# Conditional residual with adapters: first adapter and samples from a row of indices, x of slot 0 behind four chunks, last slot outside the loops

## The edit

- The adapters' indices are also loaded as one row on one partition; ACT's queue issues the two loads with one index per partition. DVE finds the first adapter as the row's minimum, and slot 0's two samples as the first two places that hold it, ahead of the counts of PE.
- x of slot 0 is loaded and turned behind four chunks, not six. PE turns chunk 0 before it gathers the table. The matmuls of y's table and the w0 work of DVE and ACT change their place among the chunks.
- SP loads x of slot 1 once the table's move to a row has landed, no longer once DVE has worked on that row.
- The loop bodies are shifted by one slot: the last slot has code of its own. In it PE does y's first half after four of the eight tiles of z's second half, and DVE turns no further x. SP stores y of the slot before.

```diff
-        TURN_ORDER = [0, 1, 2, 3, 4, 5, X0, 6, 7]
+        TURN_ORDER = [0, 1, 2, 3, X0, 4, 5, 6, 7]
-        FOR_FIRST_HALF = 7
+        FOR_FIRST_HALF = 5
 ...
@@ SyncE
-                sp.dma_start(ids_i[:, 0:1], adapter_ids...).then_inc(ids_loaded, 16)
-                sp.dma_start(ids_i[:, 1:2], cond_ids...).then_inc(ids_loaded, 16)
+            sp.dma_start(ids_row_i, adapter_ids.rearrange("(u b) -> u b", u=1)).then_inc(ids_row_loaded, 16)
 ...
-            for c in range(6):
+            for c in range(4):
                 load_first(c)
             sp.wait_ge(samples_made, 1)
 ...
-            for c in range(6, CHUNKS_PER_GROUP):
+            for c in range(4, CHUNKS_PER_GROUP):
                 load_first(c)
-            sp.wait_ge(table_ready, 1)
+            sp.wait_ge(table_moved, 16)
 ...
             load_x(1, 1)
+            sp.wait_ge(table_ready, 1)
             sp.wait_ge(groups_ready, 1)
 ...
-            store_last(sp, 0, pairs_past)
+            store_y(sp, 2 * pairs_past, 0)
+            store_last(sp, 0, pairs_past, sample, stores)
@@ TensorE
-            slot(0, 1, 0, second=True)
             with pe.Fori(0, pairs_past) as i:
-                slot(i + 1, 0, 2 * i + 1)
-                slot(i + 1, 1, 2 * i + 2)
-            def y_last(pair):
-                pe.wait_ge(y_made, PER_Y * (2 * pairs_past + 1))
-                sum_y(2 * pairs_past + 1, pair)
+                _, stores, buf = slot(i, 1, 2 * i)
+                second_half(1, stores, buf)
+                _, stores, buf = slot(i + 1, 0, 2 * i + 1)
+                second_half(0, stores, buf)
+            s, stores, buf = slot(pairs_past, 1, 2 * pairs_past)
+            def last_half(pair):
+                sum_z(1, 1, buf, pair, range(0, KT // 2))
+                pe.wait_ge(y_made, PER_Y * (2 * pairs_past) + (2 + MADE_AHEAD))
+                sum_y(s, pair, (0,))
+                sum_z(1, 1, buf, pair, range(KT // 2, KT))
+                pe.wait_ge(y_made, PER_Y * (2 * pairs_past) + (PER_Y + MADE_AHEAD))
+                sum_y(s, pair, (1,))
@@ ScalarE
+                act.dma_start(ids_i[:, 0:1], adapter_ids...).then_inc(ids_loaded, 16)
+                act.dma_start(ids_i[:, 1:2], cond_ids...).then_inc(ids_loaded, 16)
             act.wait_ge(consts_made, CONSTS)
-            act.wait_ge(w0_with_1, 1)
-            nc.scalar.activation(w0_all[:, :, 0], w0_nat, ACT.Copy).then_inc(w0_hi_made, 1)
+            nc.scalar.activation(warmed[:], ones[:, 0:1], ACT.Copy)
 ...
+            def last_half(pair):
+                across(s, 1, 0, pair)
+                keep_z_hi(s, 1, 1)
+                across(s, 1, 1, pair)
@@ VectorE
+            dve.wait_ge(ids_row_loaded, 16)
+            row_link(nc.vector.tensor_copy(ids_row, ids_row_i))
+            row_link(nc.vector.tensor_scalar(wrap_row, ids_row_i, 0.0, float(NAD), ALU.is_lt, ALU.mult))
+            row_linked()
+            row_link(nc.vector.tensor_tensor(wrapped_row, ids_row, wrap_row, ALU.add))
+            row_linked()
+            row_link(nc.vector.tensor_scalar(clipped_row, wrapped_row, 0.0, float(NAD - 1), ALU.max, ALU.min))
+            row_linked()
+            row_link(nc.vector.tensor_reduce(first_id[:], clipped_row, AX_X, ALU.min))
             dve.wait_ge(ids_loaded, 32)
+            for f, n in ((0, NAD), (1, NCOND)):
+                nc.vector.tensor_scalar(wrap[:, f:f + 1], ids_i[:, f:f + 1], 0.0, float(n), ALU.is_lt, ALU.mult)
+            row_linked()
+            nc.vector.tensor_copy(first_row[:], first_id[:]).then_inc(first_known, 1)
 ...
+            nc.vector.tensor_scalar(first_samples_i[:], places[:], 2.0 * B, None, ALU.add).then_inc(samples_made, 1)
             dve.wait_ge(counted, 1)
 ...
+            def last_half(pair):
+                add(s, 1, 0, pair)
+                keep_z_lo(s, 1, 1)
+                add(s, 1, 1, pair)
```

More of the change, by code:

```diff
@@ L94, in conditional_residual_kernel @@
         X0 = "x of slot 0"
-        TURN_ORDER = [0, 1, 2, 3, 4, 5, X0, 6, 7]
+        TURN_ORDER = [0, 1, 2, 3, X0, 4, 5, 6, 7]
         TURN_OF = {what: i for i, what in enumerate(TURN_ORDER)}
-        FOR_FIRST_HALF = 7
+        FOR_FIRST_HALF = 5
         ids_i = sb("ids_i", [P, 2], I32)
         ids = sb("ids", [P, 2])
+        ids_row_i = x_in[1][0:1, 0:B].bitcast(I32)
+        ids_row, wrap_row, wrapped_row, clipped_row, place_row, of_first, after_one = [
+            x_in[1][0:1, k * B:(k + 1) * B] for k in range(1, 8)]
+        first_id = sb("first_id", [1, 1])
+        places = sb("places", [1, 2])
+        second_place = sb("second_place", [1, 1])
+        one_again = sb("one_again", [1, 1])
+        warmed = sb("warmed", [P, 1])
         wrap = sb("wrap", [P, 2])
@@ L146, in conditional_residual_kernel @@
         firsts_ps, seconds_ps = z_ps[0][:, P:P + 5], z_ps[1][:, P:P + 5]
+        ids_row_loaded = sem("ids_row_loaded")
+        row_step = sem("row_step")
         ids_loaded = sem("ids_loaded")
@@ L209, in look, with look_first_stores @@
             return values
+        def look_first_stores(eng):
+            return eng.value_load(table_i[0:1, STORES:STORES + 1], min_val=0, max_val=2)
         def look_pairs_past(eng):
@@ L234, in of_chunk, with store_y, store, store_last @@
                 :, :, bass.ds((k % CHUNKS_PER_GROUP) * BLOCK, BLOCK)]
-        def store_last(eng, k, pairs_past):
-            s = 2 * pairs_past + 1
-            *samples, stores = look(eng, s, SAMPLE_A, SAMPLE_B, STORES)
+        def store_y(eng, s, h):
+            a, b, stores = look(eng, s, SAMPLE_A, SAMPLE_B, STORES)
+            def store(sample, lo):
+                eng.dma_start(out_rows[bass.ds(sample * C, C), :], y[h][lo:lo + C, :]).then_inc(y_stored[h], 16)
+            with eng.If(stores > 1):
+                eng.wait_ge(y_made, PER_Y * s + PER_Y + MADE_AHEAD)
+                store(a, 0)
+                store(b, C)
+            with eng.Else():
+                with eng.If(stores > 0):
+                    eng.wait_ge(y_made, PER_Y * s + PER_Y + MADE_AHEAD)
+                    store(a, 0)
+                    eng.sem_inc(y_stored[h], 16)
+                with eng.Else():
+                    eng.wait_ge(y_made, PER_Y * s + PER_Y + MADE_AHEAD)
+                    eng.sem_inc(y_stored[h], 32)
+        def store_last(eng, k, pairs_past, sample, stores):
             rows = slice(k * C, (k + 1) * C)
-            to = out_rows[bass.ds(samples[k] * C, C), :]
+            to = out_rows[bass.ds(sample * C, C), :]
             with eng.If(stores > k):
                 for n in range(NH):
-                    eng.wait_ge(y_made, PER_Y * (2 * pairs_past + 1) + 2 * n + 1 + k)
+                    eng.wait_ge(y_made, PER_Y * (2 * pairs_past + 1) + (2 * n + 1 + k + MADE_AHEAD))
                     eng.dma_start(to[:, n * HALF:(n + 1) * HALF], y[1][rows, n * HALF:(n + 1) * HALF]
@@ L252, in conditional_residual_kernel @@
         CONSTS = 7
-        MEMBER_STEP = 5
+        MEMBER_STEP = 6
         @block.gpsimd
@@ L359, in _ @@
                 sp.sem_inc(y_stored[h], STORED_AHEAD)
-            with nc.allow_non_contiguous_dma(reason="one index per partition"):
-                sp.dma_start(ids_i[:, 0:1], adapter_ids.rearrange("(b u) -> b u", u=1)).then_inc(ids_loaded, 16)
-                sp.dma_start(ids_i[:, 1:2], cond_ids.rearrange("(b u) -> b u", u=1)).then_inc(ids_loaded, 16)
+            sp.dma_start(ids_row_i, adapter_ids.rearrange("(u b) -> u b", u=1)).then_inc(ids_row_loaded, 16)
+            with nc.allow_non_contiguous_dma(reason="rows of one condition"):
                 for lo in (0, C):
@@ L483, in for_both, with sum_z @@
                     work(False)
-            def sum_z(h, n, buf, pair):
-                for t in range(KT):
+            def sum_z(h, n, buf, pair, tiles=range(KT)):
+                for t in tiles:
                     whi = w_hi[:, bass.ds(buf, 1), t, n * HALF:(n + 1) * HALF].rearrange("p a o -> p (a o)")
@@ L496, in sum_z, with sum_y @@
                         mm = nc.tensor.matmul(to, xt_lo[h][:, t, :], whi, start=False, stop=last)
-                mm.then_inc(z_summed, 1)
-            def sum_y(s, pair):
-                for n in range(NH):
+                if last:
+                    mm.then_inc(z_summed, 1)
+            def sum_y(s, pair, halves=range(NH)):
+                for n in halves:
                     for k in range(2):
@@ L507, in sum_y, with slot @@
                         mm.then_inc(y_summed, 1)
-            def slot(j, h, before, second=False):
+            def slot(j, h, before):
                 s = 2 * j + h
@@ L521, in y_before @@
                 def y_before(pair):
-                    if not second:
-                        pe.wait_ge(y_made, PER_Y * before)
+                    pe.wait_ge(y_made, PER_Y * before + MADE_AHEAD)
                     sum_y(before, pair)
@@ L527, in slot, with second_half @@
                 for_both(stores_before, y_before)
+                return s, stores, buf
```

(156 more changed lines are left out.)

38 lines of the change are left out of this document (8 added, 30 removed).

## What the kernel has to compute

```python
# x: [128, 64, 1024] f32; itok_B_0_15, itok_B_3_7: [128] int32
# L0_cond_weights: [16, 64, 64]; L1_cond_weight: [8, 1024, 1024]
def cond(x, weights, condition):
    return jnp.einsum('bct,bcd->bdt', x, weights[condition])
def adapter(x, weight, adapter_ids):
    return jnp.einsum('bsi,boi->bso', x, weight[adapter_ids])
x = x + cond(x, L0_cond_weights, itok_B_0_15)
x = x + adapter(x, L1_cond_weight, itok_B_3_7)
```

## Baseline

| what | value |
|---|---|
| time, median of 3 runs | 804.54 us (803.55 to 805.41) |
| the profiled execution | 806.59 us |
| its span, first to last instruction | 804.9 us |
| mean granted TensorE clock | 0.997 |
| PE busy | 781.7 us (97%) |
| DVE busy | 593.2 us (74%) |
| ACT busy | 457.9 us (57%) |
| POOL busy | 249.6 us (31%) |
| first matmul of z begins | 29.33 us |
| last matmul of z begins | 794.57 us, 0.40 us long |
| one matmul behind another in z | 0.23 us |

### Its profile

The page is one execution under the profiler, slowest core; times in us unless marked ns, Lnnn a source line. Parts: engine busy times, 40 slices in busy tenths (PEclk is TensorE's granted clock), DMA queues, the critical chain, the costliest instruction groups (busy, mean ns, idle before and its releaser), DMA issues.

```text
span 804.9 us, 19306 instructions
## 1 busy us (share of the span) xinstructions
PE 781.7 (97%) x3448; PEld 645.3 (80%) x3449; DVE 593.2 (74%) x700; ACT 457.9 (57%) x771; POOL 249.6 (31%) x156
## 2 busy tenths in 40 slices
PE   4899999999999999999999999999999999999995
PEld 4778788888888888888888888888888888888884
DVE  6668988778887677788876788887576756765665
ACT  2446657565665465656655576565554554555554
POOL 1224453235434202354341233543122122112210
PEclk9999999999999999999999999999999999999998
DMA  6434553444343324443432445433332233233223
GB/s 194 121 104 127 150 147 106 134 136 148 118 125 104 92 64 135 138 143 112 136 104 82 129 121 151 143 99 97 104 96 75 77 104 100 62 99 104 75 82 78
DMA packets 73953, 90.89 MB, mean 113 GB/s; under 512 B 13780, under 2 KB 64468, under 8 KB 73940
## 3 DMA queue, kind: packets, MB, share of 16 engines
q1 hardware_dynamic: 63616, 57.45, 23.7%
q10 hardware_dynamic: 10324, 33.30, 14.9%
HBM read 57.15 MB, written 33.55 MB: 113 GB/s over the span
## 4 chain that ended last, share of the span: by engine, by line
PE 89%; DMA 4%; SPq 3%; issue 2%; DVE 1%; ACTq 0%; DVEq 0%; POOL 0%; ACT 0%; POOLq 0%
PE first_ps L493 14%; PE first_ps L494 14%; PE z_ps L493 14%; PE z_ps L494 14%; PE z_ps L496 13%; PE first_ps L496 13%; PE y_ps L505 7%; DMA w_nat<-in_L_cond_weight_dram 2%; DMA y<-in_L_cond_weight_dram 1%; SPq L398 1%; SPq L415 1%; SPq L206 0%; SPq L373 0%; DVE w_turned L803 0%; DMA ids_i<-in_itok_B_dram 0%
## 5 line engine op out<-in xcount | busy, mean ns | idle before, releaser
L316 POOL TENSOR_TENSOR xt_lo<-x_turned,xt_hi 128x1024 fp32r<-128x1024 f32 x61 | 146.7, 2405 | 257.9 <-ACT xt_hi L585 256.7
L493 PE MATMUL z_ps<-w_hi,xt_hi 128*128 (+1 forms) x528 | 205.8, 390 | 0.0
L493 PE MATMUL first_ps<-w_hi,xt_hi 128*128 x528 | 205.6, 389 | 0.1
L494 PE MATMUL z_ps<-w_lo,xt_hi 128*128 (+1 forms) x528 | 205.4, 389 | 0.0
L494 PE MATMUL first_ps<-w_lo,xt_hi 128*128 x528 | 205.4, 389 | 0.0
L834 DVE TENSOR_TENSOR y<-y_ps,y 64x512 f32<-64x512 f32 x256 | 176.0, 689 | 34.7 <-ACT y L603 28.7
L496 PE MATMUL z_ps<-w_hi,xt_lo 128*128 (+1 forms) x512 | 199.2, 389 | 0.0
L496 PE MATMUL first_ps<-w_hi,xt_lo 128*128 x480 | 186.8, 389 | 0.0
L603 ACT ACTIVATE y<-y_ps 64x512 f32<-64x512 f32 x256 | 151.5, 593 | 11.7 <-issue 2.9
L590 ACT ACTIVATE z_parts<-first_ps 64x512 fp32r<-64x512 f32 x132 | 78.4, 594 | 129.7 <-PE y_ps L505 98.3
L590 ACT ACTIVATE z_parts<-z_ps 64x512 fp32r<-64x512 f32 x132 | 78.4, 594 | 127.8 <-PE y_ps L505 94.7
(11 more groups left out here) (117 smaller groups left out, 353.5 us busy)
## 6 DMA issues: line engine op xcount, KB each, us to landing
x_in<-in_x_dram SPq DMA_DIRECT2D x536, 64.0 KB, 2.6
out_dram<-y ACTq DMA_DIRECT2D x126, 256.0 KB, 3.6
w_nat<-in_L_cond_weight_dram SPq DMA_DIRECT2D x128, 128.0 KB
w_nat<-in_L_cond_weight_dram SPq DMA_DIRECT2D x4, 512.0 KB, 8.1
w_turned<-in_L_cond_weight_dram SPq DMA_DIRECT2D x2, 512.0 KB, 7.4
y<-in_L_cond_weight_dram SPq DMA_DIRECT2D x2, 512.0 KB, 10.8
x_turned<-in_L_cond_weights_dram SPq DMA_DIRECT2D x2, 256.0 KB, 3.8
x_in<-in_x_dram SPq DMA_DIRECT2D x2, 256.0 KB, 9.8
```

The source lines that it names most:

```text
L316: nc.gpsimd.tensor_tensor(xt_lo[h][:], x_turned[h][:], xt_hi[h][:].bitcast(F32), ALU.subtract).then_inc(xt_lo_made, 1)
L493: nc.tensor.matmul(to, xt_hi[h][:, t, :], whi, start=(t == 0), stop=False)
L494: mm = nc.tensor.matmul(to, xt_hi[h][:, t, :], wlo, start=False, stop=last and not pair)
```

## On the chip

Run time stayed within half a per cent, down by 0.34%.

| what | before | changed |
|---|---|---|
| median (8 runs each) | 805.7 us (803.55 to 808.66) | 803.02 us (802.4 to 803.79) |
| ratio, with 95% interval | | 0.9966 (0.9952 to 0.9981) |
| the profiled execution; its span | 806.59; 804.9 us | 802.94; 801.2 us |
| first matmul of z begins | 29.33 us | 26.20 us |
| last matmul of z begins | 794.57 us | 793.44 us |

The gain is 0.34%. The median of before is of eight runs here and was 804.54 us of three runs when the prediction was made.

The account below looks back on a forecast made before the run. The prediction took the head to be limited by transfers and PE to wait for nothing from first z to last, so only head and tail could pay: 804.5 - 2.3 - 1.1 = 801.1 us, 8 chances in 10 for 799.4 to 802.8 us.

Parts of the forecast that it names:

- The head: Before the first z: first adapter known at about 4.9 us, 2.3 us sooner, so first z near 27.0 us: -2.3 us.
- Only the head and the end can pay: From first z at 29.33 us to the last slot's z, PE shows no waits; its 2.8 us lie in last y.
- The end: Behind z: transposition -1.0 us, adds -1.4 us; within z: two y matmuls +0.45 us, wait +0.9 us; together -1.1 us.
- The forecast's way to a slower kernel: Index loads on ACT's queue 2.5 us late; PE waits 0.1 us in each of 64 slots: about 809.8 us; slower 0.05.

## Looking back

### Why the prediction came out as it did

Main cause of the measured outcome: the first adapter's number comes from a minimum over one row of indices, not from PE's counts. Its first load is issued at 5.67 us and not at 8.27 us, the head is a row of transfers that moves with it, and the first z starts at 26.20 us and not at 29.33 us. With the changed head alone the kernel took 803.78 us, ratio 0.9979; with head and end together 803.50 us, 0.9972; with the end alone 806.35 us, 1.0007, which is no gain (all three with two fields of the table of slots masked to their low bits in a register behind the load, against the kernel before at 805.71 us). With the number held back so that the first load went out 2.9 us later, the first z came 2.86 us later.

The forecast lay 1.9 us under the measured 803.02 us. 1.2 us of that is the base, the time of the kernel before; 0.7 us is the gain, 2.7 us and not 3.4 us; of its terms the end fell shortest, with 0.3 us in the times and not 1.1 us.

- **The head: mechanism right, size a little low in the traces.** The forecast said 2.3 us, by an adapter known near 4.9 us, since the stretch from first issue to last chunk moves as a whole. It was known at 4.62 us and z started 3.1 us sooner in the pair of traces. Over all traces with an early first issue and all with the head of before the means differ by 3.0 us: 25.4 us (24.9 to 26.5) in seven, 28.4 us (27.9 to 29.3) in three. 2.6 us of that is the issue; the rest is the row of transfers, which took 17.3 to 18.7 us from first issue to last landing in the seven and 17.8 to 19.6 us in the three. In the times the changed head alone is worth 1.9 us.
- **Only the head and the end can pay, since PE waits for nothing between them: a wrong reading.** The forecast put all of PE's 2.8 us of waits into the last y. 0.6 us of them lie at 83 to 84 us, and by the steps from matmul to matmul the kernel before loses 1.4 us there and 2.6 us in the whole loop. That the head's gain was kept held in the pair of traces: from the first z to the last slot's second half both took 760.0 us. It was not because the loop had room. The low part of slot 2's x was ready at 51.0 us before, only 1.5 us ahead of its first matmul; with PE 3.1 us ahead and the second adapter's first chunk issued only 1.8 us sooner (37.49 and not 39.26 us), PE lost 0.5 us to it, and 1.8 us near 56 us, and was spared the losses behind them, 1.4 us at 83 us among them. In other traces less was kept: the same stretch took 761.0 us with the changed head alone and 761.6 us in the changed kernel with masks, which lost 1.9 us at slot 2's x. Taking that one piece of work ahead of the chunk removed the wait, and cost 23 us elsewhere.
- **The end: this is the term that was mis-sized.** The forecast said -1.1 us: 2.4 us less behind z, against 0.45 us for two y matmuls within z and 0.9 us for a wait there. Behind z the traces show 2.5 us less, and the 0.45 us holds. The wait cost 1.6 us. The forecast let it end where the third of the four adds of the slot before begins in the kernel before. But ACT began that slot's y 1.92 us after the start of z's second half and not 1.60 us (the trace names no wait in these 0.3 us; why they are there stays open), the first y matmul started 0.2 us behind the end of the second add, and the one behind it came 0.1 us late. That leaves 0.5 us in the traces; in the times, the end added to the changed head is worth 0.3 us (803.78 to 803.50), within the spread, and the end alone 0, in a kernel whose trace lost 1.8 us at slot 2's x.
- **What the wait costs.** With y's first half after six tiles and not four the last slot's second half of z took 5.9 us and not 7.3 us, and the kernel 802.01 us (801.61 to 802.24) against 803.50 (802.88 to 804.52): the wait took most of what the end could bring.
- **The sum and its base.** The forecast ratio, 801.1 over 804.54, is 0.9957, within the measured interval of 0.9952 to 0.9981. In time it forecast 3.4 us and got 2.7, and the measured 803.02 us lies 0.2 us above the range given. The base was a median of three runs, 804.54 us, and that it lay low was chance; eight runs gave 805.7 us, and three later groups of 27, 29 and 9 runs 805.97, 805.71 and 805.21 us. From 805.7 us the same sum gives 802.3 us. A range of 1.7 us to each side left no room for a base that moves by 1.2 us.
- **The forecast's way to a slower kernel** had two parts. The index loads on ACT's queue did not come late: the copy behind them on DVE ran at 4.49 us. That the shifted loop lets PE wait in every slot did not come about either. The nearest to it is a kernel with run-time assertions in the loads of the same two fields: it took 806.42 us, 2.9 us more than with masks.

Left open: why the second adapter's first chunk takes 8.4 to 8.7 us from issue to use in some runs and 9.2 to 10.3 us in others. With POOL's order kept, slot 2's x cost PE up to 0.7 us by the steps with the first, and 1.8 to 2.4 us with the second, behind either head; no run varied the transfers. How assertions lead to waits up to 450 us in the kernel with the changed head alone was not traced further.

### What to carry to other kernels

Where the head is a row of transfers, find the address of the first one in the cheapest way there is, even by doing a small piece of work twice; it moves the head one for one. Then follow the second chain of loads, since it must move as far as the first does. When a piece of work is moved into the middle of a saturated engine's stream, put it where its buffer is already free: two tiles later, the kernel was 1.5 us faster, where the whole rearrangement of the end had brought 0.3 us by the medians. A total of waits is no place: look where each one lies before a stretch is called free of them. And a bare idle time of zero says that an engine did not wait, not by how much it missed waiting.

### What the runs showed of the hardware

TensorE's clock drops to its lower level (1.2 GHz) for a short spell near the start in five of the eleven traces and not in the others. The windows of the changed kernel's head show it (columns: stretch, busy us and instructions of PE, PEld, DVE, ACT and POOL, granted clock, DMA share, GB/s):

```profile
16.00:20.00 4.00, 1.91 (x12) 1.73 (x13) 2.51 (x5) 3.05 (x6) 0.45 (x1) 0.94 1.01 275
20.00:24.00 4.00, 3.81 (x21) 3.46 (x20) 3.66 (x6) 2.96 (x6) 2.27 (x9) 0.63 0.67 260
24.00:28.00 4.00, 3.62 (x24) 3.34 (x25) 3.59 (x6) 2.56 (x6) 0.74 (x2) 1.00 0.39 117
```

Ahead of the fall PE had stood idle for 1.0 us before the transposes at 16.8 us and for 1.3 us before those at 19.2 us, waiting for transfers. Eight transposes took 1.94 us at 1.2 GHz and 1.16 us at 2.4 GHz. Here the fall did not hold up the head: behind it, at 24.38 us, PE still waited 0.57 us for POOL's add to a chunk. In three traces the clock also fell once inside z. In the changed kernel with run-time assertions on two loaded fields it fell from 51.9 to 54.9 us, after PE had waited 2.1 us, where matmuls of 512 columns then stood 0.43 us apart and not 0.227 us, and cost some 1.4 us (seven steps of 0.43 us for 0.227). The Trainium skill, "TensorE: Matmul & The Clock Gate", Part 1, gives 426.7 ns cold and 215.7 ns warm between the starts of such matmuls. The trace agrees with the first; 227 ns, measured here, is 11 ns above the second.

A mask on the two loaded fields cost 0.5 us at most (803.5 us against 803.02 us, within the spread), while an assertion on the same loads cost 2.9 us more.
